# Attention outputs divided and turned by transfers instead of by TensorE turns

### What is the reference?

```python
q = layernorm(q_x, ln_q_g, ln_q_b) @ Wq.T
kv = layernorm(kv_x, ln_kv_g, ln_kv_b) @ Wkv.T
# heads: q (b, 16, 1024, 16), k and v (b, 16, 77, 16)
attn = softmax(einsum('bhqd,bhkd->bhqk', q, k) * scale)
out = einsum('bhqk,bhkd->bhqd', attn, v)      # back to (b, 1024, 256)
x = q_x + out @ Wo.T + bo
h = silu(x @ W1.T + b1)                       # 1024 wide
x = x + h @ W2.T + b2
```

### Which lines change?

In every chunk but the first the turns are gone. The values and the ones are packed alternately (`v_ones` is `[NK, H, HD, 2]`), so that value and sum rows alternate along the partitions. A transfer gathers the value rows of two groups of heads into a tile of 128 partitions, another gathers one row of sums for each head onto 64 partitions x 64, VectorE inverts these, a transfer brings them back to 8 rows, and one more repeats each row 16 times over the partitions. VectorE multiplies, and the output projection reads the product. The tiles of the gathered values and the repeated reciprocals lie in the second half of `h_full`. The output projection moves behind `up` tile 6, and the scores, the splits of h and the addition of b2 move with it.

```diff
@@ SyncE
+            def gather_o(c, j):
+                t, part = j // 2, j % 2
+                sp.wait_ge(S["o_raw_ready"], upto(c, QT, j + 1))
+                sp.dma_start(sums[32 * part:32 * part + 32, t, :], o_raw[1:P:32, j, :]
+                             ).then_inc(sums_loaded[t], 16)
+                sp.dma_start(o_all[HALF * part:HALF * part + HALF, t, :], o_raw[0:P:2, j, :]
+                             ).then_inc(o_loaded[t], 16)
+            def rows_of_inv(c, t):
+                sp.wait_ge(S["inv_ready"], beyond_first(c, KT, t + 1))
+                sp.dma_start(inv_rows[HPT * t:HPT * t + HPT, :], inv[:, t, :]).then_inc(inv_rows_loaded[t], 16)
+            def spread_inv(c, t):
+                sp.wait_ge(inv_rows_loaded[t], beyond_first(c, 16, 16))
+                sp.dma_start(inv_all[:, t, :], inv_rows[HPT * t:HPT * t + HPT, :].unsqueeze(1).broadcast_to(
+                    [HPT, HD, C])).then_inc(inv_loaded[t], 16)
             def part1(core, down, nxt):
+                if core is not None and not first(core):
...
+                    gather_o(core, 0)
+                    gather_o(core, 1)
+                    rows_of_inv(core, 0)
                 if down is not None:
...
             def part2(tail, front, up, new_batch):
+                if tail is not None and not first(tail):
+                    spread_inv(tail, 0)
+                    gather_o(tail, 2)
+                    gather_o(tail, 3)
+                    rows_of_inv(tail, 1)
+                    spread_inv(tail, 1)
...
@@ ScalarE, part2
+                def o_hi(k):
+                    act.wait_ge(S["o_scaled"], beyond_first(tail, KT, k + 1))
+                    act.activation(xt[0][:, k, :], o_all[:, k, :], ACT.Copy).then_inc(S["o_hi_ready"], 1)
...
+                elif tail is not None:
+                    o_hi(0)
+                    silu(2, 3)
+                    o_hi(1)
+                    silu(4, 5)
+                    act.wait_ge(S["o_lo_ready"], upto(tail, KT, KT))
+                    silu(6, 7)
@@ VectorE
+            def invert_sums(c, t):
+                dve.wait_ge(sums_loaded[t], beyond_first(c, 32, 32))
+                dve.reciprocal(inv[:, t, :], sums[:, t, :]).then_inc(S["inv_ready"], 1)
+            def scale_o(c, t):
+                dve.wait_ge(o_loaded[t], beyond_first(c, 32, 32))
+                dve.wait_ge(inv_loaded[t], beyond_first(c, 16, 16))
+                dve.tensor_tensor(o_all[:, t, :], o_all[:, t, :], inv_all[:, t, :], ALU.mult
+                                  ).then_inc(S["o_scaled"], 1)
             def part1(core, down, nxt):
+                if down is not None:
+                    split_h(down, 2)
...
                 save_o(core, 1)
+                if core is not None and not first(core):
+                    invert_sums(core, 0)
...
@@ VectorE, part2 (not the first chunk; conditions on None left out)
+                scale_o(tail, 0)
+                invert_sums(tail, 1)
+                split_h(up, 0)
+                for t in range(KT):
+                    queries_lo(front, PROJ, t)
+                o_lo(0)
+                find_max(front, 0)
+                scale_o(tail, 1)
+                find_max(front, 1)
+                o_lo(1)
+                find_max(front, 2)
+                add_o(tail)
+                find_max(front, 3)
+                turned_max(front)
+                split_h(up, 1)
+                x2_lo(tail)
@@ TensorE, part2 (not the first chunk)
+                turn_x(front, TURNED, 0)
+                values(tail, 3)
...
+                turn_x(front, TURNED, 1)
+                up_tiles(0, 1)
+                project_q(front, PROJ)
+                up_tiles(2, 3)
+                scores(front, 0, new_batch)
+                up_tiles(4)
+                scores(front, 1, new_batch)
+                up_tiles(5)
+                scores(front, 2, new_batch)
+                up_tiles(6)
+                project_o()
+                scores(front, 3, new_batch)
+                up_tiles(7)
+                turn_max(front)
+                turn_x2()
```

More of the change, by code:

```diff
@@ L55, in first, with beyond_first @@
 def first(c):
-    return isinstance(c[0], int) and c == (0, 0)
+    return c is not None and isinstance(c[0], int) and c == (0, 0)
+def beyond_first(c, n, k):
+    return upto(step(c, -1), n, k)
 def upto(c, n, k=0):
@@ L75, in sem, with f32 @@
             return es.enter_context(nc.semaphore(name))
+        def f32(ap):
+            return ap.bitcast(F32)
         wq = [sb(f"wq_{s}", [P, KT, D], F32R) for s in ("hi", "lo")]
@@ L98, in build @@
         v_all = sb("v_all", [NK, B, D])
-        v_ones = sb("v_ones", [NK, H, 2, HD])
+        v_ones = sb("v_ones", [NK, H, HD, 2])
         xs = [sb(f"x_{u}", [P, QT, D]) for u in range(2)]
@@ L113, in build @@
         neg_max = sb("neg_max", [P, QT, H], F32R)
-        neg_max_t = sb("neg_max_t", [H, C], F32R)
+        max_inv = sb("max_inv", [2 * H, C], F32R)
+        neg_max_t = max_inv[0:H, :]
         probs = sb("probs", [P, PTR, 2, C])
@@ L118, in build @@
         o_nat = xn
+        sums = sb("sums", [HALF, KT, HALF])
+        inv = sb("inv", [HALF, KT, HALF])
+        inv_rows = f32(max_inv[H:2 * H, :])
         x2 = [sb(f"x2_{u}", [P, QT, D]) for u in range(2)]
@@ L126, in build @@
         k_rows_v = k_rows[:, :, :].rearrange("p (t g) n -> p t g n", t=KT)
+        inv_all = h_full[:, 4:6, :]
+        o_all = h_full[:, 6:8, :]
         w1_raw = h_full[:, 0:4, :].rearrange("p f n -> p (f n)").rearrange("p (k n) -> p k n", k=KT)
@@ L157, in build @@
             x2t_ps x2_hi_ready x2_lo_ready x2b_ready h_ps h_full_ready h_hi_ready h_lo_ready
-            y_ps y_ready""".split()
+            y_ps y_ready inv_ready o_scaled""".split()
         S = {n: sem(n) for n in names}
         x_loaded = [sem(f"x_loaded_{u}") for u in range(2)]
+        sums_loaded, o_loaded, inv_rows_loaded, inv_loaded = (
+            [sem(f"{n}_{t}") for t in range(KT)] for n in ("sums_loaded", "o_loaded", "inv_rows_loaded", "inv_loaded"))
         out_stored = [sem(f"out_stored_{u}") for u in range(2)]
@@ L166, in build @@
         SPLITS = ((0, 0), (0, 1), (1, 0))
-        def f32(ap):
-            return ap.bitcast(F32)
         def stacked(r):
@@ L187, in second @@
             return c is not None and isinstance(c[0], int) and c == SECOND
[L189 to L196, removed]
         def phases(eng, part1, part2):
@@ L226, in _ @@
             sp.dma_start(w2_raw, w2T).then_inc(S["w2_loaded"], 16)
-            def part1(core, down, nxt):
+            def gather_o(c, j):
[12 more added lines that the diff above has]
+                    [HPT, HD, C])).then_inc(inv_loaded[t], 16)
+            def part1(core, down, nxt):
+                if core is not None and not first(core):
+                    if second(core):
+                        sp.wait_ge(S["w2_lo_ready"], 1)
+                    gather_o(core, 0)
+                    gather_o(core, 1)
+                    rows_of_inv(core, 0)
                 if down is not None:
@@ L263, in part2 @@
                 sp.wait_ge(S["mt_ready"], upto(front, 1, 1))
-                sp.dma_start(f32(q_stack[3:P:8, :, :]), f32(neg_max_t[:]).unsqueeze(1).broadcast_to([H, NP, C])
+                sp.dma_start(f32(q_stack[3:P:8, :, :]), f32(neg_max_t).unsqueeze(1).broadcast_to([H, NP, C])
                              ).then_inc(S["q_stack_loaded"], 16)
@@ L367, in part2 @@
             def part2(tail, front, up, new_batch):
-                if tail is not None:
-                    _, u = tail
-                    pool.wait_ge(S["x2t_ps"], upto(tail, KT, KT))
+                if up is not None:
+                    _, u = up
+                    pool.wait_ge(S["x2t_ps"], upto(up, KT, KT))
                     pool.tensor_tensor(x2[u][:], x2[u][:], b2_row[:].unsqueeze(1).broadcast_to([P, QT, D]),
@@ L388, in place_values @@
             def place_values(b):
-                act.activation(v_ones[:, :, 0, :],
+                act.activation(v_ones[:, :, :, 0],
                                v_all[:, bass.ds(b, 1), :].rearrange("k o (h d) -> k (o h) d", d=HD), ACT.Copy
@@ L480, in part2 @@
                     queries_hi(front, PROJ)
-                silu(2)
                 if front is not None and new_batch:
@@ L485, in part2 @@
                     place_values(front[0])
-                if tail is not None:
+                if first(tail):
                     for k in range(KT):
@@ L489, in part2 @@
                         act.activation(xt[0][:, k, :], BANK[AB[k]], ACT.Copy).then_inc(S["o_hi_ready"], 1)
-                silu(3, 4, 5, 6, 7)
+                    silu(2, 3, 4, 5, 6, 7)
+                elif tail is not None:
[5 more added lines that the diff above has]
+                    silu(6, 7)
+                else:
+                    silu(2, 3, 4, 5, 6, 7)
                 if tail is not None:
@@ L546, in turned_max @@
                 dve.wait_ge(S["mt_ps"], upto(c, 1, 1))
```

(119 more changed lines are left out.)

### What did one profiled run look like?

How to read it: one execution, slowest core, us unless ns; L and a number is a source line. 1 busy time by engine, 2 the same in 40 slices (tenths; PEclk the granted TensorE clock), 3 DMA queues, 4 the chain that set the end, 5 groups by cost and what they waited for, 6 DMA issues and landing times.

```text
span 383.6 us, 6252 instructions
## 1 busy us (share of the span) xinstructions
PE 366.9 (96%) x2422; PEld 287.4 (75%) x2422; DVE 258.2 (67%) x443; ACT 171.7 (45%) x224; POOL 80.9 (21%) x71
## 2 busy tenths in 40 slices
PE   7988976899999999999999999999999999999996
PEld 6754564388868986788768885788758985789896
DVE  4982583688847886588857885688847891764351
ACT  3566313843555345644545255544455255431220
POOL 7579003500330024200320025101220020002000
PEclk9999998999999999999999999999999999999999
DMA  7772423035201630143201720143111520100101
GB/s 265 273 205 48 101 64 82 3 82 138 27 2 56 168 82 2 56 100 119 27 12 48 211 30 0 55 119 107 22 54 24 144 27 2 55 2 0 56 0 56
DMA packets 19365, 28.06 MB, mean 73 GB/s; under 512 B 2395, under 2 KB 11407, under 8 KB 19087
## 3 DMA queue, kind: packets, MB, share of 16 engines
q1 hardware_dynamic: 18048, 25.75, 25.4%
q10 hardware_dynamic: 1039, 1.37, 1.0%
q0 software_dynamic: 256, 0.63, 0.6%
HBM read 7.93 MB, written 4.19 MB: 32 GB/s over the span
## 4 chain that ended last, share of the span: by engine, by line
PE 82%; DVE 7%; ACT 4%; DMA 3%; SPq 2%; issue 1%; POOL 0%; ACTq 0%; POOLq 0%
PE ps L840 23%; PE ps L804 23%; PE ps L818 8%; PE ps L693 8%; PE ps L954 6%; PE ps L719 5%; PE ps L864 5%; PE ps L733 3%; DMA q_stack<-neg_max_t 2%; SPq L256 2%; ACT probs L455 2%; DVE xt_lo L659 1%; DMA o_raw<-in_ctx 1%; DVE neg_max L541 1%; DVE x2t_lo L685 1%
## 5 line engine op out<-in xcount | busy, mean ns | idle before, releaser
L455 ACT ACTIVATE probs<-ps 77x1024 f32<-77x1024 f32 x64 | 61.6, 1018 | 53.1 <-PE ps L864 53.0
L473 ACT ACTIVATE h_full<-ps,par 128x512 f32<-128x512 f32 x64 | 44.0, 689 | 83.7 <-PE ps L804 83.7
L840 PE MATMUL ps<-w_hi,h_hi 128*128 128x256 f32 x256 | 75.2, 294 | 0.1
L840 PE MATMUL ps<-w_hi,h_lo 128*128 128x256 f32 x256 | 72.1, 282 | 0.0
L840 PE MATMUL ps<-w_lo,h_hi 128*128 128x256 f32 x256 | 72.0, 281 | 0.0
L372 POOL TENSOR_TENSOR x<-x,b_row 128x1024 f32<-128x1024 f32 x8 | 20.4, 2553 | 210.8 <-PE ps L693 210.8
L840 PEld LDWEIGHTS ps<-w_hi,h_hi 128*128 128x128 f32 x256 | 48.2, 188 | 17.8 <-issue 17.5
L541 DVE TENSOR_REDUCE neg_max<-ps 128x8 fp32r<-128x616 f32 x64 | 48.0, 793 | 8.2 <-PE ps L733 8.1
L596 DVE TENSOR_TENSOR h_lo<-h_full,h_hi 128x1024 fp32r<-128x1024 f32 x32 | 51.7, 1615 | 1.1
L840 PEld LDWEIGHTS ps<-w_lo,h_hi 128*128 128x128 f32 x256 | 48.2, 188 | 0.0
L840 PEld LDWEIGHTS ps<-w_hi,h_lo 128*128 128x128 f32 x256 | 48.2, 188 | 0.0
(11 more groups left out here) (91 smaller groups left out, 532.9 us busy)
## 6 DMA issues: line engine op xcount, KB each, us to landing
q_stack<-qt_hi SPq DMA_DIRECT2D x64, 128.0 KB, 2.6
x<-in_x SPq DMA_DIRECT2D x8, 512.0 KB, 3.9
q_stack<-qt_lo SPq DMA_DIRECT2D x32, 128.0 KB, 2.6
out<-x SPq DMA_DIRECT2D x7, 512.0 KB, 2.8
q_stack<-neg_max_t SPq DMA_DIRECT2D x8, 256.0 KB, 4.3
h_full<-in_w1T SPq DMA_DIRECT2D x1, 1024.0 KB, 7.4
h_full<-in_w2T SPq DMA_DIRECT2D x1, 1024.0 KB, 9.3
probs<-in_wkvT ACTq DMA_DIRECT2D x1, 512.0 KB, 5.8
```

The costliest lines, as they stand in the source:

```text
L455: act.activation(probs[0:NK, g % PTR, :, :], PAIR[g % 2][0:NK], ACT.Exp, scale=SCALE).then_inc(S["exp_ready"], 1)
L473: act.activation(h_full[:, f, :], BANK[CD[f % 2]], ACT.Silu, bias=par[:, B1 + f:B1 + f + 1]).then_inc(S["h_full_ready"], 1)
L840: last = pe.matmul(BANK[CD[s]][:, q * D:(q + 1) * D], h[a][:, f, (2 * s + q) * P:(2 * s + q + 1) * P], w2[w][:, f, :], start=(f == 0 and q ...
```

### How long did it take before?

| | before |
|---|---|
| median of the runs | 388.09 us |
| profiled execution, its own time | 385.33 us |
| span of its profile | 383.6 us |
| TensorE matmul busy | 366.9 us (96%) |
| VectorE busy | 258.2 us (67%) |
| ScalarE busy | 171.7 us (45%) |
| TensorE busy from 178 to 217 us | 39.00 of 39.00 us |
| VectorE busy from 178 to 217 us | 29.08 us |
| granted clock of TensorE there | 1.00 |
| chain that ended last, TensorE's share | 82% |

### What was expected?

TensorE was taken to bound the kernel, at 42.6 us a phase. Turns removed save 2.61 us a phase, new waits cost 3.2: 4 us lost over six phases, about 3 in the last, some 4 gained in the first; 391 us, range 373 to 402.

### Did it help?

Run time went up by 13.0%.

The changed kernel takes 436.54 us (median of 4 runs, 435.48 to 437.67), the kernel before 386.63 us in the same comparison. The ratio is 1.130, with a 95% interval of 1.121 to 1.139: 13% slower, about 50 us, where the forecast said 391.

The account below looks back on a forecast made before the run.

Parts of the forecast that it names:

- The turns taken away: Three groups of eight turns leave TensorE in each of seven phases, 0.87 us each, 2.61 us a phase; 40.0 us without waits.
- The chain is what decides: Added transfers and scalings bring TensorE to the projection at about 19 us, not 16; 3.2 us of new waits a phase.
- The late turned maxima: The late projection pushes the turned maxima and their 4.3 us transfer toward the pair scores; no separate size given.
- a second spread takes 4.3 us: After the small rows go out, the second spread takes 4.3 us, and the second scaling ends at about 15.5 to 16 us.
- The ends and the clock: Six phases lose 0.6 us each, 4 us; the last loses about 3, the first of seven gains some 4.
- A price that was a mean of two: On VectorE the low part of the split of h, 1.7 us, stands behind the first scaling; first scores wait some 1.5 us.
- The other side: Transfers short enough that TensorE waits under 1 us a phase: about 375 us; faster by over 1% was given 0.32.

### Why was the prediction wrong?

The main cause of the 50 us: in every phase the reciprocals' way to the output projection is longer than the work that TensorE has to cover it. TensorE starts the projection 24 us after the end of a phase's first part (`part1` in the code), and has work for about 16. Of the 8 us between, about 5 are two waits. One, of 2.3 us, is for the first scaling, the multiplication of the first half of the values by their reciprocals; the low part of the queries stands behind it on VectorE. The other, of 2.7 us, is for the second scaling; the second of the chunk's four sets of maxima stands behind that. About 2 us more are the half clock that followed the first wait (an estimate, from a mean clock of 0.96 over 48 us). With this chain left out, the gathers of the values and the new order kept, the kernel took 371.7 us; with it, 436.5.

- **The turns taken away.** Forecast: 2.61 us a phase less on TensorE, 40.0 us a phase and about 370 us if nothing waits. Right: without the reciprocals' chain a phase lasted 40.3 us and the kernel 371.7.
- **The chain is what decides.** Forecast: VectorE in its fixed order waits for the second spread, the second maxima and ScalarE's activations of up tiles 4 and 5 stand behind the second scaling, and TensorE comes late to the projection. Right in kind: in the trace the spread leads to the second scaling and the second maxima, then to the up tile and the projection. It had the first scores waiting 1.5 us too, behind the first scaling and the split of h; they waited 2.3 to 2.5. The new waits were put at 3.2 us a phase, and 5.0 to 6.2 were measured in these two places. The late turned maxima, also named, cost TensorE 0.4 us in the whole kernel.
- **The step that failed: "a second spread takes 4.3 us".** The price was taken from the transfer that repeats the maxima, of equal size. That one reads 16 rows and repeats each 8 times; this one reads 8 rows and repeats each 16 times. It took 7.5 us, at 51 GB/s and a DMA share of 0.46, against 102 GB/s and 0.90. And it costs twice: the first of the two spreads puts off the first scaling, which ended 9.8 us after the end of the first part, not about 8, and it stands in front of the gather of the second half's sums, where an issue behind it took 4.27 us in place of about 0.55. So the second scaling ended 20.7 us after the end of the first part, not 15.5 to 16. With 16 source rows in both spreads, and only a small transfer more ahead of each, a spread took 4.5 us, the second scaling ended at 16.0 us and the projection began at 19.4, as forecast (15.5 to 16, and 19), and the kernel took 406.5 us: 30 of the 50 us hang on this step. The Trainium skill, DMA: Bandwidth & Descriptors, section "Why a DMA increments its semaphore by 16 and not by 1", says that such a transfer runs on the largest number of engines, up to 16, that divides the slowest dimension of both its sides, so by that rule 8 here. The shares of 0.46 and 0.90 agree. A spread from 32 rows took about 3.7 us in a single run, less again, though the share was 0.90 with 16 rows already; so the number of engines isn't all of it.
- **What stands behind the spread.** This had no term in the forecast. With the sums' gathers issued ahead of the values' gathers the kernel still took 432.6 us: a gather of 8 KB was begun some 4 us sooner and took 6.3 us in place of 2.3, until the spread was done. With the first spread issued by ScalarE, SyncE's issue was still held, 2.9 us (the kernel took 443.3 us, but ScalarE's own wait for the rows has a part in that). The Trainium skill, same page, section "Queues, rings and completion order", says that SyncE's and ScalarE's queues are rings on the same 16 engines, each drained in order. Both runs agree.
- **The ends and the clock, the other 20 us.** With the spreads at 4.5 us the kernel was still 20.8 us over the span of before, where the forecast's sum was 3. The first phase was put 4 us ahead and came 2.7 behind (without the reciprocals' chain it did come 4.1 ahead). The last was to lose 3 and lost 9.8; nothing but up tiles stands there between the values and the projection, and turning the last chunk on TensorE took 11 us off the changed kernel. The five phases between lost 8.3, not about 3: one phase, at full clock, took the 43.2 us of the forecast; in the four others the clock fell to 1.2 GHz for a few microseconds after TensorE's wait, and with a mean clock of 0.96 they took 44.3 to 44.9. Of a fall of the clock the forecast said nothing.
- **A price that was a mean of two.** Forecast: the low part of the split of h takes 1.7 us and stands behind the first scaling. There it took 1.23. The 1.7 mixed instances of 1.23 us with some of 3.3 that began while GpSimd was adding b2. The error is 0.5 us, and to the other side.
- **Not the new order.** With the turns kept and only the order changed, the kernel took 389.1 us, 1% above before.
- **The other side.** Forecast: about 375 us if the transfers are short enough. The kernel can get near it: spreads from 16 rows, the first ahead of the output store, the store behind the second, the sums gathered first, the second scaling freed of activations 4 and 5 and behind the second maxima, and the last chunk turned on TensorE make 379.9 us, a ratio of 0.987 [0.982, 0.993].

### What carries over to other kernels?

Price a transfer by one of the same shape, not only of the same size: count the source rows, since a spread from 8 rows took 7.5 us where one from 16 took 4.5. In a chain of transfers, look at what is issued behind the slow one: here a gather of 8 KB landed after it, in another order of the issues and with the slow one issued by another engine too. Work taken off the bottleneck engine is gained only where the way around is shorter than the work left to cover it, and the last chunk of a pipeline has the least cover; there the old way may be kept. Before a mean is used as a price, look at the single instances: the 1.7 us were 1.23 and 3.3.

### What did the runs show of the hardware that was not expected?

- A spread inside the chip's SBUF of 256 KB took 7.5, 4.5 and about 3.7 us from 8, 16 and 32 source rows.
- An issue of 128 KB on SyncE's queue, 0.55 us alone, took 4.27 us behind a running spread, and 2.9 us when the spread came from ScalarE's queue. With the store of 512 KB ahead and no spread, two such issues took 1.5 us together.
- A wait of TensorE of a little over 2 us was followed by some 3 us at half clock in the changed kernel (0.65 on average between 230 and 234 us, where it was 1.00 before and after). The next wait there, of 2.6 us, was followed by a clock of 1.00. With spreads from 16 rows the same waits came in five phases, and the clock fell in four of them.
- VectorE's low part of h took 3.3 us each time that it began while GpSimd was adding b2, six times in the kernel before and once in the changed one (at 345.7 us), and 1.23 us otherwise. GpSimd's additions took 2.6 us then and 2.4 to 2.5 otherwise. Why the two slow each other was not tried.
